# A fused attention and expert kernel on one core: another order of the jobs in a body's fifteen steps

### What does this kernel compute?

```
q = ln(fp8_linear(x, wq));  k = ln(fp8_linear(x, wk));  v = fp8_linear(x, wv)
core = softmax(q k^T / sqrt(128)) v              # 2 key tiles of 128
qx = ln(fp8_linear(x, wqx)); kx, vx = split(ctx @ w_kv_x.T); kx = ln(kx)
xout = softmax(qx kx^T / sqrt(128)) vx           # 13 key tiles of 128
x = x + tanh(g) * (quantized(concat(core, xout)) @ wproj.T) * scale
x = x + tanh(g_ffn) * experts(layernorm(x))
```

### Which lines change?

Only the order and the places of the work change; no instruction is added or left out. The second self turn (ST1) goes from step 0 to step 2, the first maxima (MS0, MX0) from steps 2 and 3 to steps 3 and 4, the second key turn (KT1) from step 6 to 7, SP1 from 7 to 6, OT from 9 to 10, and the maxima MX1 to MX6 take other places. The chain begins in step 9 where it began in 8, and ends in 12 where it ended in 11. ScalarE's ten scalings come as 1, 6 and 3 in steps 12, 13 and 14, where they came as 4, 5 and 1. The split of an expert weight piece comes two steps earlier (ScalarE step 3, GpSimd step 4), and so does the rounding difference on GpSimd (step 4).

```diff
-STEP_JOBS = {0: ["ST0", "ST1"], 1: ["KV6"], 2: ["MS0", "KT0"], 3: ["MX0"], 4: ["KV0"], 5: ["MX4", "SP0"], 6: ["MS1", "KT1"],
-             7: ["KV1", "SP1"], 8: ["MX1", "KV2"], 9: ["OT", "MX3"], 10: ["NS"], 11: ["KV3"], 12: ["KV4", "MX6", "MX5"],
-             13: ["MX2", "MX7"], 14: ["KV5", "NC"]}
+STEP_JOBS = {0: ["ST0"], 1: ["KV6"], 2: ["KT0", "ST1"], 3: ["MS0"], 4: ["MX0", "KV0"], 5: ["MX4", "SP0"],
+             6: ["MS1", "SP1"], 7: ["KT1", "KV1"], 8: ["MX2", "MX1"], 9: ["MX5", "KV2"], 10: ["OT", "NS"],
+             11: ["KV3"], 12: ["KV4", "MX3"], 13: ["MX6", "MX7"], 14: ["KV5", "NC"]}
...
-        PIECE_HI_STEP, PIECE_LO_STEP = 5, 6
+        PIECE_HI_STEP, PIECE_LO_STEP = 3, 4
...
-        SCALE_STEPS = {12: (0, 4), 13: (4, 9), 14: (9, 10)}
+        SCALE_STEPS = {12: (0, 1), 13: (1, 7), 14: (7, 10)}
...
-        SELF_CHAIN = {8: 7, 9: 5, 10: 2, 11: 99}
+        SELF_CHAIN = {9: 8, 10: 4, 11: 4, 12: 99}
...
-                    if attend and ot and k == 6:
+                    if attend and ot and k == 4:
                         self.round_difference(ro[:], self.at - 1, ro_sum, ro_done)
```

### What does the profiler show before the change?

How to read it: one execution, slowest core, us unless ns; L and a number is a source line. 1 busy time by engine, 2 the same in 40 slices (tenths; PEclk the granted TensorE clock), 3 DMA queues, 4 the chain that set the end, 5 groups by cost and what they waited for, 6 DMA issues and landing times. The chain is left out here.

```text
span 3546.1 us, 82210 instructions
## 1 busy us (share of the span) xinstructions
PE 2875.2 (81%) x27075; PEld 2105.8 (59%) x27075; DVE 2904.3 (82%) x7496; ACT 2316.7 (65%) x6360; POOL 1309.1 (37%) x1435
## 2 busy tenths in 40 slices
PE   0488879787888878787888879787888879988687
PEld 0356656565666656565666656565666656666455
DVE  6588898888978988888879888889879898887533
ACT  0366767677757767676757767576757777777232
POOL 2133443344433443344433443344434443444211
PEclk9899999999999999999999999999999999999899
DMA  5000000000000000000000000000000000000612
GB/s 203 31 9 18 17 27 28 18 18 27 21 25 17 17 27 27 18 18 27 20 25 17 17 27 28 18 18 27 21 25 17 17 27 16 18 20 19 193 60 81
DMA packets 83403, 115.50 MB, mean 33 GB/s; under 512 B 7328, under 2 KB 67616, under 8 KB 82208
## 3 DMA queue, kind: packets, MB, share of 16 engines
q1 hardware_dynamic: 81440, 105.86, 9.4%
q0 software_dynamic: 1536, 4.20, 0.4%
HBM read 83.54 MB, written 26.49 MB: 31 GB/s over the span
## 5 line engine op out<-in xcount | busy, mean ns | idle before, releaser
L1149 POOL TENSOR_TENSOR p_lo<-p_f,p_hi 128x512 f16<-128x512 f32 x448 | 539.4, 1204 | 1607.0 <-ACT p_hi L762 1606.9
L653 PE MATMUL o_ps<-v_hi,p_hi 128*128 128x129 f16 (+1 forms) x3840 | 719.7, 224 | 109.5 <-DVE p_lo L992 80.7
L655 PE MATMUL o_ps<-v_hi,p_lo 128*128 128x129 f16 (+1 forms) x3840 | 717.1, 224 | 0.0
L654 PE MATMUL o_ps<-v_lo,p_hi 128*128 128x128 f16 (+1 forms) x3840 | 716.3, 223 | 0.0
L706 ACT ACTIVATE raw_k<-work 128x256 f32<-128x256 f32 (+1 forms) x448 | 165.0, 368 | 672.9 <-PE work L563 672.0
L761 ACT ACTIVATE p_f<-score 128x512 f32<-128x512 f32 (+1 forms) x960 | 577.0, 601 | 25.7 <-PE score L634 18.0
L762 ACT ACTIVATE p_hi<-score 128x512 f16<-128x512 f32 (+1 forms) x960 | 583.1, 607 | 0.0
L563 PE MATMUL work<-wkv_hi,ctx_hi 128*128 128x256 f16 (+1 forms) x1664 | 467.0, 281 | 113.0 <-DVE selfT_lo L901 67.0
L914 DVE TENSOR_REDUCE mx<-work 128x1 f32<-128x834 f32 x512 | 510.2, 1016 | 14.9 <-PE work L583 13.7
L992 DVE TENSOR_TENSOR p_lo<-p_f,p_hi 128x512 f16<-128x512 f32 (+1 forms) x512 | 476.0, 930 | 45.6 <-ACT p_hi L762 34.8
L653 PEld LDWEIGHTS o_ps<-v_hi,p_hi 128*128 128x128 f16 (+1 forms) x3840 | 382.5, 100 | 171.8 <-DVE p_lo L992 91.5
(11 more groups left out here) (260 smaller groups left out, 6768.0 us busy)
## 6 DMA issues: line engine op xcount, KB each, us to landing
smooth<-inv_smooth SPq DMA_DIRECT2D x64, 256.0 KB, 3.4
piece<-in_w_experts SPq DMA_DIRECT2D x64, 216.0 KB, 3.1
w_split<-piece_hi SPq DMA_DIRECT2D x64, 108.0 KB, 2.8
w_split<-piece_lo SPq DMA_DIRECT2D x64, 108.0 KB, 3.0
ctx_in<-in_ctxT SPq DMA_DIRECT2D x8, 833.0 KB, 4.6
w_stage<-in_w_self SPq DMA_DIRECT2D x8, 768.0 KB, 6.5
ctx_in<-in_ctxT SPq DMA_DIRECT2D x8, 768.0 KB, 4.8
ew_hi<-w_split SPq DMA_DIRECT2D x1, 6048.0 KB, 24.6
```

What stands on the lines that cost most here:

```text
L653: nc.tensor.matmul(o, ph, v_hi[0:r, ap, k, :], start=first and j in (0, 3), stop=False, skip_group_check=True)
L654: nc.tensor.matmul(o[:, 0:D], ph, v_lo[0:r, ap, k, :], start=False, stop=False, skip_group_check=True)
L655: last = nc.tensor.matmul(o, pl, v_hi[0:r, ap, k, :], start=False, stop=final, skip_group_check=True)
L1149: nc.gpsimd.tensor_tensor(p_lo[0:r, m % RING, :], p_f[0:r, m % RING, :], p_hi[0:r, m % RING, :], ALU.subtract).then_inc(plo_pool, 1)
```

### What were the times without the change?

| | before |
|---|---|
| median of 3 runs | 3549.94 us (3545.43 to 3550.84) |
| profiled execution, its own time | 3548.13 us |
| its span | 3546.1 us |
| TensorE busy (matmul) | 2875.2 us, 81% |
| VectorE busy | 2904.3 us, 82% |
| ScalarE busy | 2316.7 us, 65% |
| GpSimd busy | 1309.1 us, 37% |
| granted TensorE clock, mean | 0.961 |

### Faster or slower?

New time over old: 1.0708, so slower.

| | before | after |
|---|---|---|
| median | 3549.94 us | 3798.77 us (3796.36 to 3813.79) |
| ratio | | 1.0708, 95% interval 1.0683 to 1.0733 |
| profiled span | 3546.1 us | 3796.8 us |
| TensorE busy | 2875.2 us | 2967.5 us |
| VectorE busy | 2904.3 us | 3041.6 us |

The account below looks back on a forecast made before the run. No engine was taken as full; TensorE's idle gaps, some 7.5 of about 49 us a body, set the gain. 67 us less, about 25 more at MX1 and 10 elsewhere gave about 30 us less: 3520 us, range 3465 to 3575.

Parts of the forecast that it names:

- VectorE does the same work as before: Whole body loop: VectorE's work was taken as unchanged, so part of the 67 us gained comes back as other waits.
- KV6's wait: TensorE's wait for the `work` slot that ST0 had, 67.0 us in 58 waits: forecast to go, 67 us at most.
- other waits: TensorE's new or longer waits: about 25 us more at MX1 and about 10 us more elsewhere.
- 80.7 for p_lo: TensorE's p_lo waits, 80.7 us: might fall by some 10 us in step 10 and rise at step 14.
- MX1's wait: TensorE's largest wait, 124.5 us, taken as mostly MX1 waiting for KV1's slot: expected to grow by 10 to 40 us.
- The first maximum behind the chain: VectorE's queue: a maximum of 1.0 us now ahead of KV0's v_lo, so SP0's wait (36.9 us) may grow.
- The strongest way to the other side: Chain and scalings end later, delaying KV5, NC and next ST0: 1 us more per body, about 3585 us; slower's chance 0.25.
- the wait for NC's row: TensorE's wait for the row of NC, 39.1 us in the kernel before: forecast unchanged.

### Why was the prediction wrong?

The forecast was 3520 us, 30 us faster; measured were 3798.77 us, 249 us slower.

**Main cause: two GpSimd instructions that read SBUF were put next to VectorE's serial chain of step 3.** With the rounding difference and the split of the weight piece put back into their old steps, and all else as changed, the kernel took 3583.97 us: 215 of the 249 us. With these two moved alone in the kernel before, it took 3776.77 us: 225 us more. The chain is the one of small instructions on 7 numbers a partition that make statistics of the keys. One of these that starts while such a GpSimd instruction runs lasts until that one ends: L164 took 2.05 us beside the difference (2.13 us) and L165 0.92 us beside the split (1.01 us), where 0.17 us is their rule. With fills, which read nothing, in the place of both, the kernel took 3568.35 us and the instructions beside a fill took 0.17 us each. This is what the Trainium skill states on its page "SBUF — State Buffer", under "Who interferes with whom": VectorE with two SBUF inputs contends with a GpSimd instruction that reads SBUF, not with one that only writes, and a tensor_scalar in a mode of two ports contends too. The traces agree with it for the instructions with two inputs and for the fill; the chain's TENSOR_SCALAR (L162) was held too, for 1.06 us, but no row here shows its mode.

**The step that failed** is the one by which VectorE does the same work as before, so that the sum had terms for the job order only: 67 us less for KV6's wait and about 35 us more of other waits. The moved GpSimd instructions, in plain sight in the diff, had no term; GpSimd's low share (37% busy) let me pass them over. The kernel before already showed the price: L936, the first of the chain, took 0.77 us beside GpSimd's p_lo where its successors took 0.17 us. The term would have been 2.05 + 0.92 less 0.34, some 2.6 us a body, 168 us over 64 bodies; the chain's instructions took 337.4 us in the changed kernel and 169.1 us with the two put back. In their old step the two hold VectorE up as well: with them put back its busy time falls by 97.9 us and not by 168 us. What costs is that the held instruction now stands ahead of what TensorE waits for.

**The amplifier was not foreseen either.** The stretched chain makes TensorE wait 3.7 us (median of 63 bodies). In the body shown the granted clock after this wait had means of 0.62 and 0.52 over two stretches of 2 us, so it was at its lower level of 1.2 GHz for most of 4 us; in the same place it stayed at 1.00 with the two instructions put back. TensorE's busy time is 2967.5 us against 2896.0 us there, and its waits for an earlier maximum's slot are 269.2 us against 102.7 us. So about 167 us of waits and 71 us of slower matmuls, less what other waits gave back, stand behind the 215 us.

**KV6 and its wait: right in mechanism, nothing in the sum.** KV6 no longer waits for ST0's slot: the 67.0 us are gone in every kernel with the new order. But with GpSimd's placement and the first maximum's place undone, the rest of the change came to 3555.92 us against 3551.81 us, ratio 1.0012: not 30 us faster. I had forecast about 35 us of new waits. In fact nearly all of 147.7 us of waits went (67.0 for ST0, 80.7 for p_lo, of which I had counted on 10) and others came: ST1's turn for KV6's slot (43.3 us), maxima for the slot of an earlier maximum (36.5 us), projections for a maximum's slot (36.3 us, 4.4 before), and the products of the output for the outputs taken before them (47.3 us, 28.1 before). The order moved TensorE's waits around and left the sum. How much of that is VectorE's load rather than the pairing of slots was not tried.

**MX1's wait was a misreading.** The largest wait of the kernel before, 124.5 us of maxima (L583) for the slot of a key and value projection, was put down to MX1, which takes KV1's slot, and forecast to grow by 10 to 40 us. Each body runs eight maxima in a fixed order, and by this order 104.4 us of it, in 63 bodies, are MX5's in step 12, which takes KV4's slot; MX1 has 11.0 us, in 8 bodies. In one body MX5 is the only maximum that waits:

```profile
1518.00 0.53 PE L583 MATMUL work<-kxT_hi,selfT_hi 128*128 128x417 f16 x2 [1.37 <-DVE v_lo L892]
```

In the changed kernel MX5 stands in step 9 and this wait of its is gone. MX3 and MX6 take the slots of KV3 and KV4 in its place and wait 61.6 and 40.7 us, MX1 0.8 us; together with it the group is 103.1 us. So the total fell a little, for another reason than any that was weighed.

**The first maximum behind the chain** I had named only as 1.0 us ahead of KV0's split. It costs more: moved back ahead of the chain, it gives 79 us with GpSimd's instructions beside the chain (3719.72 us) and 28 us without them (3583.97 to 3555.92 us). The prediction overlooked that the next maximum, MX4, takes MX0's slot, with the whole chain between.

**The strongest way to the other side,** a late end of the chain and of the scalings, was not what happened: with both of them still late, the kernel was within 4 us of the one before, and the wait for NC's row was 38.8 us (38.5 us as changed) against 39.1 us.

### What carries over to other kernels?

When a diff moves an instruction of GpSimd, lay its old and new neighbours on VectorE side by side in the timeline: GpSimd's share (37% here) does not tell the cost. Each one that reads SBUF can cost VectorE up to its whole length, even where VectorE's own instruction is tiny, and what counts is who waits behind the held instruction. Keep such GpSimd instructions away from a serial chain of small ones that a buffer for TensorE waits behind; VectorE's work that reads PSUM was not held up here, so it is the neighbour to try, though no run here moved them there. Work that frees a buffer for TensorE belongs ahead of a chain in VectorE's queue. A wait of TensorE that comes back in each round of a loop (3.7 us here) can cost more than itself, as slower matmuls came behind it. And a group of waits on one line is not yet one job's wait: here the position in the body told MX5 from MX1.

### What did the runs show of the hardware?

- An instruction of 0.17 us on 7 numbers a partition lasted 2.05 us, for as long as GpSimd's neighbour did; the cost is set by GpSimd's instruction, and one VectorE instruction pays it at each of GpSimd's, not all of the chain: 1.06, 2.05 and 0.92 us in a row beside 1.16, 2.13 and 1.01 us.
- Work of VectorE with a PSUM operand did not pay: v_lo (L892) took 0.41 us beside GpSimd's scaling of the keys (L1127, 1.67 us), and 0.42 us elsewhere.
- Nor did the statistics of the tokens (L884, BATCH_NORM_STATS2), which read one tensor and have all of it in SBUF: none of 640 took over 0.289 us in the changed kernel, though a p_lo of GpSimd ran beside many of them.
- TensorE's granted clock: 1.00 through a gap of about 1 us, 0.62 and 0.52 in the 4 us behind one of 3.71 us. From the start of MX4's matmuls the mean of the next 4 us was below 0.9 in 57 of 64 cases as changed (median wait 3.7 us), and in none of 64 with the two instructions back (median 1.05 us). From the end of SP0's wait it was so in 59 of 64 with the two moved in the old order (3.3 us), and in 26 of 64 in the changed kernel with the first maximum ahead of the chain (2.7 us). Over the whole run it was 0.969 with the two instructions back, 0.946 as changed, and 0.935 with them moved in the old order.
